# Where a row norm is done: gamma and beta onto VectorE in the gated linear attention, the output rows of the softmax attention onto GpSimd

### Which function is being tuned?

```python
# layer 0 attention: gated linear attention, chunk = 64
o = o * rsqrt(mean(o * o) + EPS) * rms_w;  o = o * silu(x @ Wg);  o = o @ Wo
# what stands at its end in the kernel: two norms over 256 columns
xt  = layernorm(x + o)                                           # residual row
normed = (xt - mu) * rsqrt(var + LN_EPS) * ln_gamma + ln_beta    # input of the experts
# layer 1 attention: two causal softmaxes per head, B = 4, S = 1024, 16 heads
attn = softmax(q1 k1) - lam * softmax(q2 k2)
out  = rms_norm(attn @ v);  out = out @ Wo + bo
x    = layernorm(x + out)
```

### What does the change do?

In the first stage GpSimd no longer touches the normed rows. VectorE does both in eight instructions, first (x - mean) * gamma and then * rs + beta; its subtraction that forms `XTL` for the next step moves behind the state updates, and the two copies of the turned rows to SBUF (`NTT`) move from VectorE to ScalarE, except in the last step. In the softmax attention the norm of the output rows (`norm_two`) moves from VectorE to GpSimd, and VectorE's moments wait for it, since they overwrite its means. TensorE waits for a load of values, queries, keys or rows only at the first use of the buffer, and ScalarE for the products that free an exponential's buffer only at the first exponential of a block.

```diff
@@ -199,9 +199,9 @@
                 e.dma_start(x_out[:, :, u, :], XS[u % 2][:]).then_inc(xs_st[u % 2], 16)
                 if u + 2 < 8:
                     e.wait_ge(xs_st[u % 2], nth(u))
-                    e.wait_ge(S.n2, u + 1)
+                    e.wait_ge(S.nr, u + 1)
                     e.dma_start(XS[u % 2][:], x_in[:, :, u + 2, :]).then_inc(xs_ld[u % 2], 16)
-                e.wait_ge(S.nr, u + 1 + (u == 7))
+                e.wait_ge(S.nr, u + 1)
                 e.dma_start(xn_out[:, :, u, :], nav[:, :, u, :]).then_inc(S.g_nst, 16)
 
     def pool(e):
@@ -221,14 +221,6 @@
                 if t == 0:
                     e.wait_ge(S.g_ld_tri, 64)
                     e.tensor_scalar(WO[:], WO[:], RMS[:, 0:1], None, ALU.mult).then_inc(S.wor, 1)
-            if t > 0:
-                e.wait_ge(S.n2, u + 1)
-                if u == 0:
-                    e.wait_ge(S.g_ld_out, 64)
-                nb = 4 if t < 8 else 2
-                n = own.pool.on(e.tensor_tensor(nav[:, 0:nb, u, :], nav[:, 0:nb, u, :], GAM[:].unsqueeze(1).to_broadcast([128, nb, 256]), ALU.mult))
-                e.wait_ge(own.pool.sem, n)
-                e.tensor_tensor(nav[:, 0:nb, u, :], nav[:, 0:nb, u, :], BET[:].unsqueeze(1).to_broadcast([128, nb, 256]), ALU.add).then_inc(S.nr, 1)
 
     def act(e, side):
         def explog():
@@ -356,6 +348,12 @@
                     for i, d in enumerate((GAM, BET)):
                         n = own.act.on(e.activation(GE[:, 256 * i:256 * i + 256], d[:], ACT.Square, accum_out=K.GBN[:, i:i + 1]))
                     e.wait_ge(own.act.sem, n)
+                if t > 0:
+                    for k in HALF:
+                        e.wait_ge(S.pe_nt, 2 * u + k + 1)
+                        if u > 0:
+                            e.wait_ge(S.pe_x1, u + 2)
+                        e.activation(NTT[:, k], rows(PS[:, out_banks(t)[2][k], :]), ACT.Copy).then_inc(S.ntt, 1)
                 for b in QUAD:
                     e.wait_ge(S.pe_o, 8 * t + 4 + finished[b])
                     e.wait_ge(S.gg, 2 * t + 2)
@@ -446,10 +444,14 @@
                 side.add_shared(e, 0)
             if t > 0:
                 e.wait_ge(S.rs, 2 * u + 2)
-                layernorm_apply(e, K, xu, [nav[:, b, u, :] for b in QUAD])[-1].then_inc(S.n2, 1)
-            if t < 7:
-                e.wait_ge(S.xhi, t + 2)
-                e.tensor_tensor(XTL[:], XTS[(t + 1) % 2][:], XTH[:].bitcast(F32), ALU.subtract).then_inc(S.xlo, 1)
+                if u == 0:
+                    e.wait_ge(S.g_ld_out, 64)
+                for b in QUAD:
+                    n = own.dve.on(e.scalar_tensor_tensor(out=nav[:, b, u, :], in0=xu[b], scalar=K.MV[:, b, 0:1], in1=GAM[:], op0=ALU.subtract, op1=ALU.mult))
+                for b in QUAD:
+                    e.wait_ge(own.dve.sem, n - 3 + b)
+                    a = e.scalar_tensor_tensor(out=nav[:, b, u, :], in0=nav[:, b, u, :], scalar=K.RS[:, b:b + 1], in1=BET[:], op0=ALU.mult, op1=ALU.add)
+                a.then_inc(S.nr, 1)
 
             def bring_logits(u):
                 e.wait_ge(S.pe_lg, u + 1)
@@ -470,8 +472,7 @@
             def turn_out():
                 for k in HALF:
                     e.wait_ge(S.pe_nt, 2 * u + k + 1)
-                    if u > 0:
-                        e.wait_ge(S.pe_lg, u)
+                    e.wait_ge(S.pe_lg, u)
                     e.tensor_copy(NTT[:, k], rows(PS[:, nt_bank[k], :])).then_inc(S.ntt, 1)
 
             if t < 8:
@@ -489,8 +490,9 @@
                                 e.wait_ge(S.g_cleared, 2)
                             e.scalar_tensor_tensor(out=ST8[:, 1 - c, h, b, :], in0=ST8[:, c, h, b, :], scalar=ecol,
                                                    in1=PS[:, bank[(5, 1)[c] + h], 128 * b:128 * b + 128], op0=ALU.mult, op1=ALU.add).then_inc(S.ss, 1)
-                if t > 0:
-                    turn_out()
+                if t < 7:
+                    e.wait_ge(S.xhi, t + 2)
+                    e.tensor_tensor(XTL[:], XTS[(t + 1) % 2][:], XTH[:].bitcast(F32), ALU.subtract).then_inc(S.xlo, 1)
                 for b in QUAD:
                     src = squares[0] if t == 7 and b == 3 else squares[b]
                     e.wait_ge(S.sq, 4 * t + b + 1)
@@ -507,10 +509,6 @@
                 if t < 7:
                     low(2 * t + 1)
             else:
-                e.wait_ge(S.n2, u + 1)
-                own.dve.on(e.tensor_tensor(nav[:, 2:4, u, :], nav[:, 2:4, u, :], GAM[:].unsqueeze(1).to_broadcast([128, 2, 256]), ALU.mult))
-                e.wait_ge(own.dve.sem, own.dve.n)
-                e.tensor_tensor(nav[:, 2:4, u, :], nav[:, 2:4, u, :], BET[:].unsqueeze(1).to_broadcast([128, 2, 256]), ALU.add).then_inc(S.nr, 1)
                 side.gate_up(e, 1, 0)
                 side.gate_up(e, 1, 1)
                 turn_out()
@@ -735,7 +733,7 @@
 
     def done(e):
         e.wait_ge(S.lg, 8)
-        e.wait_ge(S.nr, 9)
+        e.wait_ge(S.nr, 8)
         e.wait_ge(S.g_st0, 64)
         e.wait_ge(S.g_st1, 64)
         e.wait_ge(S.g_nst, 176)
@@ -1974,6 +1972,14 @@
             e.tensor_tensor(oh[:, 16 * i:16 * i + 16, :], oh[:, 16 * i:16 * i + 16, :],
                             MS[:, 16 * i:16 * i + 16].unsqueeze(2).to_broadcast([128, 16, 16]), ALU.mult).then_inc(S.osc1, 1)
 
+        def norm_two(b, q):
+            e.wait_ge(S.rs4, 2 * b + q // 2 + 1)
+            for i in HALF:
+                x, c = X[:, 8 * b + 2 * q + i, :], 2 * (q % 2) + i
+                a = e.tensor_scalar(x, x, K.MV[:, c, 0:1], K.RS[:, c:c + 1], ALU.subtract, ALU.mult)
+            if q % 2:
+                a.then_inc(S.xd, 1)
+
         def low_rows(v):
             e.wait_ge(S.mhi, v + 1)
             if v > 1:
@@ -1996,6 +2002,8 @@
                 add_heads(w - 1)
             if c == "end" and k in squared:
                 square(w // 8 - 1, squared[k])
+            if c == "end" and k in normed:
+                norm_two(w // 8 - 1, normed[k])
             if c == "end" and k in scaled:
                 scale(w // 8 - 1, scaled[k])
         add_heads(31)
@@ -2048,7 +2056,7 @@
             for i, x in zip(scores_of(w, s), HALF):
                 kb, _ = single_turns["score", i]
                 e.wait_ge(S.pe_sc, i + 1)
-                if m >= NE:
+                if m >= NE and i == exps_to(m):
                     e.wait_ge(S.pe_av, m - NE + 1)
                 elif i == 0:
                     before.done(e)
@@ -2182,17 +2190,11 @@
         def moments(b, q):
             c, t0 = 2 * (q % 2), 8 * b + 2 * q
             e.wait_ge(S.op, 4 * b + q + 1)
+            if 2 * b + q // 2:
+                e.wait_ge(S.xd, 2 * b + q // 2)
             a = layernorm_stats(e, own.dve, K.ST[:, c:c + 2, :], K.MV[:, c:c + 2, :], [X[:, t0 + i, :] for i in HALF])
             if q % 2:
                 a.then_inc(S.mv4, 1)
-
-        def norm_two(b, q):
-            e.wait_ge(S.rs4, 2 * b + q // 2 + 1)
-            for i in HALF:
-                x, c = X[:, 8 * b + 2 * q + i, :], 2 * (q % 2) + i
-                a = e.tensor_scalar(x, x, K.MV[:, c, 0:1], K.RS[:, c:c + 1], ALU.subtract, ALU.mult)
-            if q % 2:
-                a.then_inc(S.xd, 1)
 
         for w, s, c, k in steps():
             if c == "m" and w + 2 < 32:
@@ -2211,8 +2213,6 @@
                     matrix_parts(join_half[w][s][0])
                 if k in meant:
                     means_of(b, meant[k])
-                if k in normed:
-                    norm_two(b, normed[k])
                 if k in added:
                     add_out(b, added[k])
                     moments(b, added[k])
@@ -2265,7 +2265,8 @@
                     e.wait_ge(S.sel, 8 * w + kt + 1)
                 else:
                     e.wait_ge(S.ex, exps_to(m + 1))
-                e.wait_ge(vp_ld[b % 2], 16 * (b // 2 + 1))
+                if g == 0 and m % 12 == 0:
+                    e.wait_ge(vp_ld[b % 2], 16 * (b // 2 + 1))
             c0, c1 = (256 * half, min(n, 256 * half + 256))
             for jj in QUAD:
                 hd = 2 * g + jj // 2
@@ -2280,7 +2281,8 @@
             q, k = QS[v % 4], KS[v % 4]
             if free:
                 e.wait_ge(*free)
-            e.wait_ge(qk_ld[v % 4], 128 * (v // 4 + 1))
+            if u == 0:
+                e.wait_ge(qk_ld[v % 4], 128 * (v // 4 + 1))
             i, y, c0, n = parts[0]
             masked = c0 + n == 128 * (i + 1)
             if masked:
@@ -2345,7 +2347,8 @@
                     kb, free = single_turns["score", i]
                     if free:
                         e.wait_ge(*free)
-                    e.wait_ge(row_ld[w % 4], 64 * (w // 4 + 1))
+                    if s == 0 and y == 0 and x == 0:
+                        e.wait_ge(row_ld[w % 4], 64 * (w // 4 + 1))
                     if i == 0:
                         e.wait_ge(S.ones_k, 128)
                     c = n * y if two else 0
```

(2 more changed lines are left out.)

### What does the profiler show before the change?

How to read it: one execution, slowest core, us unless ns; L and a number is a source line. 1 busy time by engine, 2 the same in 40 slices (tenths; PEclk the granted TensorE clock), 3 DMA queues, 4 the chain that set the end, 5 groups by cost and what they waited for, 6 DMA issues and landing times.

```text
span 2333.0 us, 50379 instructions
## 1 busy us (share of the span) xinstructions
PE 2158.9 (93%) x17816; PEld 1352.9 (58%) x17816; DVE 1576.2 (68%) x2696; ACT 1233.2 (53%) x2365; POOL 675.3 (29%) x765
## 2 busy tenths in 40 slices
PE   7999999889999999995776899999999999999998
PEld 5788777456666666664654344444444444447886
DVE  4666666643333333335989999989989998925878
ACT  5656565213333323332331599988888888863110
POOL 1111111102333333333557133343243243222000
PEclk9999999989999999997987799999999999998999
DMA  4323324652222222223333011101002001200000
GB/s 138 127 101 120 107 99 182 216 195 43 55 36 37 38 37 36 36 35 133 125 139 138 20 59 35 38 30 59 34 30 61 32 30 47 66 20 1 28 19 28
DMA packets 90042, 163.96 MB, mean 70 GB/s; under 512 B 16224, under 2 KB 64352, under 8 KB 88144
## 3 DMA queue, kind: packets, MB, share of 16 engines
q1 hardware_dynamic: 76176, 141.98, 17.7%
q0 software_dynamic: 13632, 18.77, 5.0%
HBM read 99.70 MB, written 60.49 MB: 69 GB/s over the span
## 4 chain that ended last, share of the span: by engine, by line
PE 56%; DVE 16%; ACT 3%; issue 3%; DMA 1%; SPq 0%; POOL 0%; DVEq 0%; ACTq 0%
PE PS L2272 9%; DVE NM L2156 9%; PE PS L1448 8%; PE PS L58 6%; PE PS L60 6%; PE PS L59 6%; PE PS L2352 6%; PE PS L2296 4%; PE PS L1433 2%; DVE TT L1641 2%; DVE X L2544 2%; PE PS L2226 1%; PE PS L2291 1%; PE PS L2317 1%; DVE PP L1624 1%
## 5 line engine op out<-in xcount | busy, mean ns | idle before, releaser
L2156 DVE TENSOR_REDUCE NM<-PS 128x2 f32<-128x1024 f32 (+3 forms) x608 | 673.1, 1163 | 57.7 <-PE PS L2296 54.2
L2059 ACT ACTIVATE E<-PS 128x512 f32<-128x512 f32 (+2 forms) x1280 | 625.3, 556 | 92.6 <-PE PS L2352 77.6
L2272 PE MATMUL PS<-E,VP 128*32 128x256 f32 (+1 forms) x5120 | 364.1, 370 | 6.0 <-ACT OT L2093 2.3
L1993 POOL TENSOR_SCALAR_AFFINE_SELECT E<-E 128x512 f32<-128x512 f32 x256 | 163.3, 638 | 376.0 <-ACT E L2059 374.9
L1245 DVE SCALAR_TENSOR_TENSOR XIL<-PS,XSC,XIH 128x128 f16<-128x128 f32 x142 | 43.3, 346 | 335.6 <-ACT XIH L1041 335.6
L1076 ACT ACTIVATE HB<-PS 128x768 f32<-128x768 f32 x71 | 57.5, 810 | 301.0 <-PE PS L1433 301.0
L2272 PEld LDWEIGHTS PS<-E,VP 128*32 128x32 f32 x5120 | 111.1, 108 | 171.9 <-issue 85.9
L2352 PE MATMUL PS<-QK 50*128 50x512 f16 (+3 forms) x1152 | 196.7, 332 | 6.1 <-ACT E L2059 4.0
L1448 PE MATMUL PS<-WALL,HB 128*128 x852 | 195.7, 379 | 1.0 <-ACT HB L1076 1.0
L2296 PE MATMUL PS<-QK 48*128 48x512 f16 (+3 forms) x1152 | 185.2, 342 | 6.3 <-DVE NM L2156 6.0
L985 POOL DMA_INDIRECT XB<-x_normed,IDX x71 | 70.9, 999 | 365.6 <-DVE GAT L1261 315.8
(11 more groups left out here) (354 smaller groups left out, 3993.2 us busy)
## 6 DMA issues: line engine op xcount, KB each, us to landing
parts<-PP SPq DMA_DIRECT2D x32, 512.0 KB, 3.0
WIN<-in_we SPq DMA_DIRECT2D x16, 768.0 KB, 5.3
QK<-parts SPq DMA_DIRECT2D x96, 128.0 KB
WALL<-pairs_of_weights SPq DMA_DIRECT2D x7, 1536.0 KB
pairs_of_weights<-WPH SPq DMA_DIRECT2D x16, 384.0 KB, 2.4
pairs_of_weights<-WPL SPq DMA_DIRECT2D x16, 384.0 KB, 3.3
WALL<-in_we SPq DMA_DIRECT2D x8, 768.0 KB
QK<-parts SPq DMA_DIRECT2D x96, 64.0 KB
```

Source lines behind the costliest of these rows:

```text
L1993: e.affine_select(out=E[:, m % NE, :, 0:128], in_=E[:, m % NE, :, 0:128], pattern=[[0, 4], [1, 128]], compare_op=ALU.is_ge, fill=0.0, base ...
L2059: e.activation(dst, src, ACT.Exp, scale=unit).then_inc(S.ex, 1)
L2156: e.tensor_reduce(dst, src, AX, ALU.max).then_inc(S.mx, 1)
L2272: a = e.matmul(PS[32 * jj:32 * jj + 32, 7, 512 - n + c0:512 - n + c1], VP[b % 2][:, kt, 17 * hd:17 * hd + 32], E[:, m % NE, jj, c0:c1], st ...
```

### What were the times without the change?

| | us |
| --- | --- |
| median of 3 runs | 2336.41 (2335.39 to 2339.7) |
| the profiled execution's own time | 2334.71 |
| its span in the profile | 2333.0 |
| TensorE busy | 2158.9 (93%) |
| VectorE busy | 1576.2 (68%) |
| ScalarE busy | 1233.2 (53%) |
| GpSimd busy | 675.3 (29%) |
| chain that ended last: TensorE, VectorE, ScalarE | 56%, 16%, 3% of the span |
| 150 to 300 us (first stage): TensorE, VectorE, GpSimd busy | 142.08, 97.62, 23.20 of 150 |
| 1500 to 1800 us (softmax attention): TensorE, VectorE, ScalarE, GpSimd busy | 293.86, 275.49, 262.63, 113.34 of 300 |

### What was predicted before the run?

It took TensorE to set the pace in the first stage, and TensorE and VectorE in turns to bound the softmax attention. Sum: 2336.4 - 11 - 3.5 - 2 = 2320 us, between 2309 and 2331.

### Did it help?

New time over old: 0.9958, so close to no change.

The changed kernel takes 2326.99 us (median of 5, 2324.4 to 2329.45) against 2336.41 us before (median of 5, 2334.72 to 2339.7): a ratio of 0.9958, with a 95% interval of 0.9944 to 0.9973. The span of the profiled execution went from 2333.0 to 2326.8 us.

What follows compares the result with a forecast made beforehand.

Steps and rivals of the forecast that it cites:

- 1.6 us of the 2.2 us in each of seven steps: 11 us: First stage: of TensorE's wait for GpSimd's beta, at most 2.2 us, 1.6 us goes in each of seven steps, 11 us.
- The state updates start about 0.5 us later.: First stage, VectorE: 1.7 us is added ahead of the state updates and the 1.2 us subtraction leaves.
- 3.5 us off the path: Softmax attention: moving the norm to GpSimd takes 0.58 us off the path in six steps, 3.5 us.
- strongest way to a slower time: Softmax attention: GpSimd's norm, 2.9 us a step, holds back diagonal masks in six steps, 17 us; about 2342 us; slower 0.06.
- The waits left out ... 2 us, a guess.: Waits left out, nearly always long fulfilled: leaving them out was guessed to give 2 us.

### Why was the prediction right in the sum and wrong in its terms?

The main cause of the outcome: taking gamma and beta off GpSimd in the first stage gave 20.6 us, and putting the norm of the output rows on GpSimd, ahead of the diagonal masks that TensorE's products with the values wait for, cost 16.0 us in the softmax attention. The 16.0 us are what its ten steps with or behind such a wait took more than with that norm alone put back on VectorE (its whole stretch from step 0 to step 31 took 792.8 against 775.3 us, and 1.5 us of that difference lie in steps that vary between executions). The medians differ by 9.4 us in all, the two profiled executions by 6.1 us. The forecast of 16 us less, 2320 us, held 2327 us in its range by luck, because two misses of opposite sign met.

- **First stage, "1.6 us of the 2.2 us in each of seven steps: 11 us".** The mechanism, TensorE's wait for GpSimd's beta, was right and the term too small: 20.6 us. All of the wait went, 14.5 us in seven waits. Left out was what a wait does to the clock: behind five of the seven TensorE ran for a while at 1.2 GHz, where eight turns took 1.97 us instead of 1.15 and 32 products 2.90 instead of 2.27, 1.45 us each time, 7.2 us in all. A new wait of 1.2 us, in the second step, for the subtraction that was moved behind the state updates goes off: 14.5 + 7.2 - 1.2 = 20.5 us.
- **"The state updates start about 0.5 us later."** An instruction with two tile inputs took 0.48 us and not 0.41, so more is added ahead of the updates: eight took 3.3 us a step, where the four norms before took 1.4 us, which is 1.9 us and not 1.7. Without the other two moves (the copies of the turned rows to ScalarE, the subtraction behind the updates) it would have mattered: with gamma and beta alone on VectorE the stage gave 15.1 us, and TensorE waited about 0.5 us twice per step for the state updates. The forecast gave the copies no time of their own; the two moves together are 5.5 us of the gain.
- **Softmax attention, "3.5 us off the path".** Wrong in sign: 15.6 us were added. What the move takes off VectorE is real but smaller, 0.36 us in a step (25.60 to 25.23 us where GpSimd does the norm at an idle place), 1.8 us in the five steps where it can be read. The step that failed is the one after it: the sum put no price on where GpSimd does the work. It takes instructions in order, so four tiles of 1.22 us stood between two masks, TensorE waited 2.46 to 2.48 us for the second, and in four of five steps the clock fell behind it; steps of 25.6 us became 27.8 to 28.5 us. The forecast named just this as its strongest way to a slower time and put 17 us on it, but gave a slower time a chance of 0.06. That 17 us is near the measured 16.0 is luck too: it came from six steps of 2.9 us of GpSimd's work, and what was paid was five waits of some 2.5 us and the lower clock behind four of them. The 2.9 us priced a tile at 0.72 us, from a GpSimd multiply by one scalar column, where the norm, a subtraction and a multiplication by two scalar columns, took 1.22 us. And the 2342 us given for that case keep all of the 11 us of the first stage (2336.4 + 17 - 11), though only part of them was said to stay.
- **"The waits left out ... 2 us, a guess."** TensorE and ScalarE now wait for a buffer only at its first use. That is worth about 0.8 us in the 24 of 31 steps that recur closely, and 0.02 to 0.03 us in a step that nothing else touches. A fulfilled wait cost next to nothing, though 2,397 of them went on TensorE.

Left open: with that norm on GpSimd at a place with little idle time (0.83 us before the next mask), executions fell into two groups some 10 us apart, and only one of the shorter group was traced. Which of the two moves in the first stage gave the 5.5 us is open too.

### What carries over to other kernels?

Before work goes to an engine with much idle time, look at what stands behind it in that engine's order and who waits for that: here the same work, 4.85 us a step in six steps, cost 16.0 us in all ahead of the masks and nothing in a gap of 4.78 us a few places on. Price a wait of the pacing engine as the wait plus what the clock takes behind it, by comparing the same instructions there and elsewhere in the trace. When two changes come in one edit and the time hardly moves, follow one event per stage through both traces before saying that neither did much.

### What did the runs show of the hardware?

- TensorE's clock fell from 2.4 to 1.2 GHz behind five of seven waits for beta and behind four of five waits for a mask, in otherwise busy stretches, so that a wait of 2.2 us cost 2.2 us without the fall and 3.6 to 3.8 us with it. Behind the waits of 0.4 to 0.6 us with gamma and beta alone on VectorE, and behind five waits of 1.05 us with the norm at another place, it did not fall in those traces. The length of one wait does not decide it alone: in step 25 of the changed kernel the clock fell at 1912.5 us, behind waits of 0.98 and 0.31 us close together. The Trainium skill (TensorE: Matmul & The Clock Gate, Part 1) describes the lower level as the default that activity lifts. The traces here agree as to the two levels: the granted clock was 0.50 behind such a wait, and 1.00 over a step without one.
- GpSimd took 1.22 us for a subtraction and multiplication by scalar columns over 128x256 fp32 values, for which VectorE took 0.48 us a tile on average (0.41 us in the median). The Trainium skill (GPSIMD Engine Reference, section 4.1, Engine selection) calls elementwise work with one input "roughly line-rate" on GpSimd; here it took 2.5 times as long as on VectorE, and the measurement decides.

```profile
L1979 POOL TENSOR_SCALAR X<-X,MV,RS x24: 1217/1219/1237, 1592.8 to 2071.5; 128x256 f32<-128x256 f32 x24
L2193 DVE TENSOR_SCALAR X<-X,MV,RS x24: 399/408/726, 1614.9 to 2077.7; 128x256 f32<-128x256 f32 x24
```

The lines are of the changed kernel and of the kernel before: least, median and longest time in ns, then the first and the last start.

- VectorE's row maxima from PSUM were hardly slowed by GpSimd's norm. With the norm at places 5 and 6 of the next step, the fifteen that ran wholly beside it took 1.23 us each; with the norm on VectorE the median of such a one is 1.22 us.
